# Clamping against the negated threshold on GpSimd in a fused attention and expert layer

## The diff under test

The tile `tau` and the operation that fills it are dropped. GpSimd takes min(-R, -tau) in place of max(R, tau), and the correction of the means becomes -mean + neg_tau. The update of `neg_tau` now raises `tau_ready` itself, so the correction and the clamps of `finals` wait on `tau_ready`; the small operations that `small_done` counts go from 49 to 45 for each pair and step.

```diff
-SMALL_OPS = 49
-BIG = 3e38
+SMALL_OPS = 45
...
-        tau = tile("tau", [P, 2, MH])
...
-                        last = pool.tensor_scalar(r[:, i, j, e, :], R[:, pair[i], j, e, :], BIG, tau[:, i, 2 * j + e:2 * j + e + 1],
-                                                  ALU.min, ALU.max)
+                        last = pool.tensor_scalar(r[:, i, j, e, :], R[:, pair[i], j, e, :], -1.0, neg_tau[:, pair[i], 2 * j + e:2 * j + e + 1],
+                                                  ALU.mult, ALU.min)
...
                 if k > 0:
                     there = slice(2 * ACT_DUOS, MH)
-                    dve.tensor_tensor(mean[:, :, there], mean[:, :, there], neg_tau[:, pair[0]:pair[0] + 2, there], ALU.add).then_inc(m.small_done, 1)
+                    dve.wait_ge(m.tau_ready, b * (STEPS * 2 * EVALS) + (turn(s, pair) * EVALS + k))
+                    dve.scalar_tensor_tensor(mean[:, :, there], mean[:, :, there], -1.0, neg_tau[:, pair[0]:pair[0] + 2, there],
+                                             ALU.mult, ALU.add).then_inc(m.small_done, 1)
                     dve.wait_ge(m.small_done, small_n.value(b, small_n.more()))
...
                 if k == 0:
-                    dve.tensor_scalar(nt, change, -by, None, ALU.mult).then_inc(m.small_done, 1)
+                    dve.tensor_scalar(nt, change, -by, None, ALU.mult).then_inc(m.tau_ready, 1)
                 else:
-                    dve.scalar_tensor_tensor(nt, change, -by, nt, ALU.mult, ALU.add).then_inc(m.small_done, 1)
-                dve.wait_ge(m.small_done, small_n.value(b, small_n.more()))
-                dve.tensor_scalar(tau[:, :, :], nt, -1.0, None, ALU.mult).then_inc(m.tau_ready, 1)
-
+                    dve.scalar_tensor_tensor(nt, change, -by, nt, ALU.mult, ALU.add).then_inc(m.tau_ready, 1)
...
             def finals(t, s):
-                dve.wait_ge(m.small_done, small_n.value(b, small_n.n))
+                dve.wait_ge(m.tau_ready, b * (STEPS * 2 * EVALS) + (nth(s, t) // 2 * EVALS + EVALS))
                 final(t, s)
```

More of the change, by code:

```diff
@@ L1300, in sums, with second_moment @@
                     stats_n.more()
-            def second_moment(pair, k):
+            def second_moment(pair, k, s):
                 bnv = bn[:, k % 2, :, :, :].rearrange("p i j (e q) -> p i (j e) q", e=2)
@@ L1320, in move, with newton @@
                 if k == 0:
-                    dve.tensor_scalar(nt, change, -by, None, ALU.mult).then_inc(m.small_done, 1)
+                    dve.tensor_scalar(nt, change, -by, None, ALU.mult).then_inc(m.tau_ready, 1)
                 else:
-                    dve.scalar_tensor_tensor(nt, change, -by, nt, ALU.mult, ALU.add).then_inc(m.small_done, 1)
-                dve.wait_ge(m.small_done, small_n.value(b, small_n.more()))
-                dve.tensor_scalar(tau[:, :, :], nt, -1.0, None, ALU.mult).then_inc(m.tau_ready, 1)
-            def newton(pair, k):
-                mean, q = second_moment(pair, k)
+                    dve.scalar_tensor_tensor(nt, change, -by, nt, ALU.mult, ALU.add).then_inc(m.tau_ready, 1)
+            def newton(pair, k, s):
+                mean, q = second_moment(pair, k, s)
                 dve.scalar_tensor_tensor(den[:, :, :], q, 3.0, mean, ALU.add, ALU.mult).then_inc(m.small_done, 1)
@@ L1339, in newton, with hermite @@
                 move(pair, k, step[:, :, :], 1.0 / MN)
-            def hermite(pair, k):
-                mean, q = second_moment(pair, k)
+            def hermite(pair, k, s):
+                mean, q = second_moment(pair, k, s)
                 before = bn[:, 1 - k % 2, :, :, :].rearrange("p i j (e q) -> p i (j e) q", e=2)[:, :, :, 1]
@@ L1377, in hermite, with update @@
                 move(pair, k, step[:, :, :], 1.0 / MN)
-            def update(pair, k):
+            def update(pair, k, s):
                 if k < NEWTON:
-                    newton(pair, k)
+                    newton(pair, k, s)
                 else:
-                    hermite(pair, k)
+                    hermite(pair, k, s)
             def chunk(n):
@@ L1421, in _ @@
                         coming_maxima(coming, other, 0)
-                        update(pair, 0)
+                        update(pair, 0, s)
                         chunk(at)
@@ L1427, in _ @@
                         coming_maxima(coming, other, 2)
-                        update(pair, 1)
+                        update(pair, 1, s)
                         coming_maxima(coming, other, 3)
@@ L1433, in _ @@
                         sums(2, 1)
-                        update(pair, 2)
+                        update(pair, 2, s)
                         coming_maxima(coming, other, 4)
@@ L1442, in _ @@
                         chunk(at + 3)
-                        update(pair, 3)
+                        update(pair, 3, s)
                     elif coming < STEPS:
```

## What the kernel has to compute

```python
def entmax15(x):
    x = (x - jnp.max(x, -1, keepdims=True)) / 2.0
    xs = jnp.flip(jnp.sort(x, -1), -1)
    rho = jnp.arange(1, x.shape[-1] + 1, dtype=x.dtype)
    mean = jnp.cumsum(xs, -1) / rho
    meansq = jnp.cumsum(xs * xs, -1) / rho
    ss = rho * (meansq - jnp.square(mean))
    tau = mean - jnp.sqrt(jnp.clip((1.0 - ss) / rho, 0.0, None))
    support = jnp.sum(tau <= xs, -1, keepdims=True)
    tau_star = jnp.take_along_axis(tau, support - 1, -1)
    return jnp.square(jnp.clip(x - tau_star, 0.0, None))
...
for _ in range(NUM_STEPS):                      # 3 steps, 8 heads, N = 256
    scores = jnp.einsum('bhsd,hnd->bhsn', xi, K) * beta
    w = entmax15(scores)
    xi = jnp.einsum('bhsn,hnd->bhsd', w, V)
...
x = x + _L0_attn_ref(_layernorm(x, axis=-1), ...)
x = x + _L0_ffn_ref(_layernorm(x, axis=-1), ...)   # causal attention, then top 6 of 16 experts
```

## Where the time went without the edit

| | us |
|---|---|
| median of three runs (lowest, highest) | 2008.12 (2001.43, 2009.08) |
| profiled execution, its span | 2004.42, 2002.6 |
| PE busy | 1811.3 (90%) |
| DVE busy | 1347.8 (67%) |
| ACT busy | 1030.1 (51%) |
| POOL busy | 618.5 (31%) |

### Profiler output for the unedited kernel

How to read it: one execution, slowest core, us unless ns; L and a number is a source line. 1 busy time by engine, 2 the same in 40 slices (tenths; PEclk the granted TensorE clock), 3 DMA queues, 4 the chain that set the end, 5 groups by cost and what they waited for, 6 DMA issues and landing times. The chain is left out here.

```text
span 2002.6 us, 26486 instructions
## 1 busy us (share of the span) xinstructions
PE 1811.3 (90%) x8514; PEld 1480.7 (74%) x8514; DVE 1347.8 (67%) x4175; ACT 1030.1 (51%) x2458; POOL 618.5 (31%) x1048
## 2 busy tenths in 40 slices
PE   7765589999899899999999989999999989999898
PEld 6654467778777777778777777777777777777787
DVE  4999975444999975443899995443899996443311
ACT  3766545552666654552577653553467753554111
POOL 0544515540344331220234431221243441221022
PEclk9886799999999999999999999999999999999899
DMA  4222217731322213221222223220232221420264
GB/s 134 79 79 95 90 65 265 249 121 51 101 87 98 93 61 116 81 68 42 73 93 93 92 98 106 74 74 11 72 117 92 93 84 58 143 74 22 97 209 150
DMA packets 87097, 195.27 MB, mean 98 GB/s; under 512 B 10352, under 2 KB 37744, under 8 KB 86960
## 3 DMA queue, kind: packets, MB, share of 16 engines
q1 hardware_dynamic: 84272, 191.47, 28.5%
q10 hardware_dynamic: 2688, 2.11, 0.4%
HBM read 165.62 MB, written 27.92 MB: 97 GB/s over the span
## 5 line engine op out<-in xcount | busy, mean ns | idle before, releaser
L580 PE MATMUL bank<-tT_hi,w_parts 128*128 128x512 f32 x800 | 289.8, 422 | 19.6 <-ACT act_g L598 10.2
L1299 DVE BATCH_NORM_STATS2 bn_True<-r_True 128x6 f32<-128x512 f32 x432 | 268.9, 693 | 2.3 <-ACT r_True L1143 2.3
L890 POOL TENSOR_SCALAR r_True<-R_True,tau_True 128x256 f32<-128x256 f32 x432 | 197.7, 479 | 171.0 <-DVE tau_True L1325 171.0
L1143 ACT ACTIVATE r_True<-R_True,neg_tau_True 128x256 f32<-128x256 f32 x432 | 179.4, 498 | 85.3 <-DVE tau_True L1325 85.3
L563 POOL TENSOR_TENSOR act_g<-act_g,cwB 128x512 f32<-128x512 f32 x88 | 112.1, 1274 | 351.2 <-ACT act_g L598 351.2
L1593 POOL TENSOR_SCALAR prob_of<-prob_of,rinv_of 128x128 f32<-128x128 f32 x192 | 101.1, 547 | 332.7 <-DVE rinv_of L1787 332.7
L945 PE MATMUL bank<-fold_G,wT_True 128*128 128x256 f32 x768 | 175.7, 382 | 26.5 <-ACT R_True L1133 18.1
L580 PEld LDWEIGHTS bank<-tT_hi,w_parts 128*128 128x128 f32 x800 | 153.7, 192 | 58.1 <-DVE hidden L606 13.4
L1133 ACT ACTIVATE R_True<-bank,one_less_max_True 128x256 f32<-128x256 f32 x288 | 112.0, 472 | 155.6 <-DVE one_less_max_True L1279 155.6
L590 PE MATMUL bank<-wd,hidden 128*128 128x256 f32 x800 | 189.2, 380 | 1.2 <-DVE hidden L606 1.2
L945 PEld LDWEIGHTS bank<-fold_G,wT_True 128*128 128x128 f32 x768 | 143.0, 190 | 52.0 <-issue 25.7
(11 more groups left out here) (266 smaller groups left out, 3834.0 us busy)
## 6 DMA issues: line engine op xcount, KB each, us to landing
w_parts<-halves SPq DMA_DIRECT2D x132, 512.0 KB, 3.4
first_w<-halves SPq DMA_DIRECT2D x32, 512.0 KB, 3.3
w_parts<-halves SPq DMA_DIRECT2D x16, 1024.0 KB, 5.7
halves<-parts_beside_first SPq DMA_DIRECT2D x25, 512.0 KB, 2.9
wd<-in_wd SPq DMA_DIRECT2D x100, 128.0 KB, 3.4
halves<-parts_False SPq DMA_DIRECT2D x24, 512.0 KB, 2.9
cwB<-cw_dram SPq DMA_DIRECT2D x32, 256.0 KB, 3.9
tT<-in_units SPq DMA_DIRECT2D x25, 256.0 KB, 3.6
```

Of the source, the lines that this page charges most:

```text
L580: last = pe.matmul(self.ps[bank[which]][:, :], self.wgu[:, n % BUFS, w, which, c, :], t[:, c, :], start=(i == 0), stop=(i == len(terms) - 1))
L890: last = pool.tensor_scalar(r[:, i, j, e, :], R[:, pair[i], j, e, :], BIG, tau[:, i, 2 * j + e:2 * j + e + 1], ALU.min, ALU.max)
L1143: last = act.activation(r[:, i, j, e, :], R[:, pair[i], j, e, :], ACT.Relu, bias=neg_tau[:, pair[i], 2 * j + e:2 * j + e + 1])
L1299: dve.bn_stats(bn[:, k % 2, i, j, :], r[:, i, j, :, :].rearrange("p e n -> p n e")).then_inc(m.stats_done, 1)
```

## A guess before measuring

VectorE was taken to bound the memory attentions: 20.2 us saved by the copies less 3.6 us for the corrections left 16.6 us, of which four fifths, 13 us, would get through, giving 1995 us, with a range of 1986 to 2003.

## Timing with the edit

Change in run time: +10.1%.

The changed kernel takes 2207.51 us (2205.06 to 2212.85, 4 runs) against 2007.54 us before: a ratio of 1.1008, with a 95% interval of 1.0989 to 1.1028. It is about 200 us slower. The profiled execution has a span of 2205.9 us against 2002.6, 203.3 us more.

What follows compares the result with a forecast made beforehand.

Steps and rivals of the forecast that it cites:

- What bounds the kernel: In the memory attentions VectorE sets the pace, busy 46.42 of 50 us in the first and 95.46 and 93.25 of 100 beside the experts.
- The removed copy: At the end of each of 96 threshold updates, dropping the copy saves 0.21 us on VectorE's chain, 20.2 us in all.
- The sweep "should not change": GpSimd's sweep with mult and min keeps its time, judged by two multiplications on 128x256 elements at 490 ns against 479.
- The reason given why a longer operation would be hidden: Even 11 ns more on each of GpSimd's 576 sweep operations is hidden, as the sweep waits for the threshold far longer than it works.
- The way to a slower kernel: GpSimd's sweep of 8 at half speed, 7.6 us for 3.8; VectorE waits about 2 us in 72 rounds, about 2140 us.
- The correction of the means, priced at 0.05 us more: On VectorE, 72 corrections get a second wait and a multiplication, together 0.05 us each, or 3.6 us.

## Review

### Why the prediction was wrong

**What bounds the kernel: right for the kernel before.** VectorE was said to set the pace in the memory attentions, as it was busy 46.42 of 50 us in the first and 95.46 of 100 in a later one. With the copy gone and the old pair of operations in the sweep, the kernel sped up by 0.5%: VectorE's chain counts, almost fully in the first attention and by about half in the others (see the next step). In the changed kernel GpSimd's sweep has become a link of the chain.

**The removed copy: right in direction, over-sized.** Dropping the copy of the threshold was forecast to save 0.21 us in each of 96 updates, of which about 13 us would get through. With only the sweep's operations put back the kernel took 1993.32 us against 2002.68 us before (ratio 0.9952, 0.9933 to 0.9971): about 10 us, between 6 and 13. The traces of these two kernels, whose spans differ by 12.8 us, show where it fell short. By the end of the first attention VectorE was 4.5 us ahead in 24 updates, nearly the full 5.0; the 72 beside the experts gained 7.2 of 15.1 us, under half, where the forecast let more through. One update in four could not give 0.21 us: after the last of a round the next operation in VectorE's order is a clamp that did not wait for the copy and started 0.09 us behind its start (1080.98 against 1080.89 us), and there the first attention mostly gained only 0.07 to 0.09 us. What took the rest beside the experts was not settled; VectorE's waits for TensorE's scores did not grow (43.6 us before, 42.4 us then). Beside the slow sweep the same copy is worth more: putting it back in the changed kernel gave 2224.46 us, about 19 us more by the ratios to before and 16.6 us by the spans. There the clamps too wait for the end of the update, and nearly every update added about 0.2 us.

**The sweep "should not change": this is the step that failed, and the main cause of the loss.** Its price was taken from another tensor_scalar on GpSimd, with two multiplications, that takes 490 ns on 128x256 elements where the sweep with min and max took 479. Two fast pairs were read as if every pair were fast. The sweep with mult and min takes 1146 ns, 2.4 times as long. A sweep of eight operations grows from 3.65 to 8.99 us, VectorE waits 198.3 us more ahead of its `bn_stats` in 72 rounds, 195.0 us of it for GpSimd's results, and the span grew by 203.3 us. The reason given why a longer operation would be hidden, that the sweep waits for the threshold far longer than it works, was a misreading: in the kernel before, beside the experts, GpSimd waited 171.0 us for it against 197.7 us of work (in the first attention 117.7 against 65.8), and of the 5.3 us by which a sweep grew VectorE waited 2.75 us. With min and max back in the sweep (at the negated threshold, and without the correction of the means) and the rest of the change's schedule kept, the operation took 479 ns again and the loss was gone; with the copy of the threshold back and mult, min kept the loss stayed (ratio 1.1105). The operations of the sweep alone make the change slow.

**The way to a slower kernel: the right engine and chain, too short, and with the wrong reason.** It was named as a half-speed sweep that makes VectorE wait 2 us a round, about 2140 us, with a chance of 0.04. It was 2.4 times and 2.75 us. The reason given, a pointer on the second operation, could have been struck out from the diff: the sweep before has its pointer on the second operation too and takes 479 ns, while in another run of the kernel before max, min with the pointer on the first takes 1145.

**What a column costs on GpSimd.** GpSimd's scaling of the attention weights, a tensor_scalar with two multiplications, takes 391 ns on 128 columns and 708 on 512 in the kernel before: (708 - 391) / 384 = 0.83 ns a column, with a fixed part of about 285 ns. The clamp written as mult, max takes 719 ns on 128 columns and 1154 on 256: 3.4 ns a column, with a fixed part of about 284 ns. So between these two pairs it is the cost of a column that differs, by a factor of four. The Trainium skill, "GPSIMD Engine Reference", section 4.1, calls one-input elementwise work on GpSimd "roughly line-rate"; with its clock of 1.2 GHz (section 1) one column a cycle would be 0.83 ns, an estimate. The trace agrees for mult, mult, and contradicts it for the slow form with its 3.4 ns. There the measurement decides.

```profile
L1593 POOL TENSOR_SCALAR prob_of<-prob_of,rinv_of 128x512 f32<-128x512 f32 x48 | 34.0, 708 | 0.0
...
L1593 POOL TENSOR_SCALAR prob_of<-prob_of,rinv_of 128x128 f32<-128x128 f32 x48 | 18.8, 391 | 332.7 <-DVE rinv_of L1787 332.7
```

**A smaller cost of the same cause.** The correction of the means, priced at 0.05 us more, takes 366 ns in the mean beside the experts and 829 in the first attention, against 168 before: 34.6 us in all instead of 12.1.

```profile
L1308 DVE SCALAR_TENSOR_TENSOR bn_True<-bn_True,neg_tau_True 128x8 f32<-128x8 f32 x54 | 19.7, 366 | 1.2
L1308 DVE SCALAR_TENSOR_TENSOR bn_False<-bn_False,neg_tau_False 128x8 f32<-128x8 f32 x18 | 14.9, 829 | 0.4
```

It is not its new form that is slow, since in the same form it took 184 ns beside the experts with the fast sweep (there with a mean as its second input in place of the threshold). After a slow sweep it comes while GpSimd runs its next operation: in one round of the first attention it started at 156.78 us, within a GpSimd product that ran from 156.65 for 1.27 us, and ended 0.02 us after it. All 45 corrections that took over 0.3 us ended 0.02 to 0.03 us after such a product that had started ahead of them; the other 27 took 0.16 to 0.17 us. The Trainium skill, "SBUF — State Buffer", section "Who interferes with whom", states that a VectorE instruction with two inputs in SBUF contends with a GpSimd instruction that reads SBUF, and the first to start keeps the other out until it ends; the trace agrees. Part of these stalls has only moved here from later operations of the update: one of them (`s`, beside the experts) took 226 ns in the mean before and takes 181 now.

### What to carry to other kernels

On GpSimd a tensor_scalar's price must be read from a row with the same two operations in the same order, with constant and pointer in the same places; shape and operand kinds are not enough. Ahead of exchanging an operation for an equivalent one on an engine that looks idle, work out at which duration it would enter the chain: here the sweep of eight grew by 5.3 us and VectorE waited 2.75 us more a round, so only about 2.6 us of it were idle time that cost nothing. A change that drops one small operation and alters another is best measured in two parts.

### What was unexpected of the hardware

On GpSimd tensor_scalar has a fast form at 476 to 490 ns on 128x256 elements, seen for min, max (constant first, pointer second) and mult, mult (pointer first), and a slow one at 1143 to 1154 ns, seen for mult, min; mult, max; max, mult; max, max; max, min and add, max. A single max takes 922 ns, almost twice as long as min and max together. Why these pairs differ can't be read from a trace and stays open.
